# Latent attention: rotary partners by a lane shuffle, and the first half of the tokens begun inside the causal attention's output products

## The chip, the cores and the metric

The kernel runs on one core of one Trainium2 chip. The metric is device microseconds of one execution; the number given is the median of several runs. Engines are named as the profile names them: PE (TensorE matmul), PEld (its weight load), DVE (VectorE), ACT (ScalarE), POOL (GpSimd) and SP (SyncE, which issues the transfers).

## The reference

A decoder of two layers on 4 x 256 tokens of width 256, float32, with a layernorm after each of six sublayers (A to F in the kernel). The change lies in the fifth, a latent attention with rotary position parts, and touches the end of the fourth, a causal attention with 16 heads of 128:

```
z   = softmax(causal(q k^T / sqrt(128))) v
out = sum over heads of z[h] @ W_O[h]                     # "output products"

kv_c = kv @ W_kvc;  q_c = q @ W_dq                        # 64 and 96 wide
q_rope = rope(q_c @ W_qr);  k_rope = rope(kv_c @ W_kr)    # 64 per head
score = (q_nope . k_nope + q_rope . k_rope) / sqrt(192), banded by token ids
out = softmax(score) v, joined over heads, @ W_o
rope(x1, x2) = (x1 cos - x2 sin, x1 sin + x2 cos)
```

The kernel folds W_uk into the query weights, so that a head's query is 64 "absorbed" values beside 64 rotary ones, and folds W_uv into the output weights.

## The kernel before, in words

All stages are written out by hand, one instruction stream per engine, ordered by semaphores. Each engine works through its stream in order; a wait holds all that stands behind it on that engine.

**Stage D, causal attention.** Sixteen heads of four score blocks. The output products, `mm(i, out)`, run per tile of 128 tokens (eight tiles): 16 matmuls of 256 columns, one per head, into one PSUM bank. Tiles 0 and 1 run inside the last head; the others in `tail_pe`, which issues mm(i), then `turn(i-2)` (two transposes of the normalised tile into bank 4 or 5). DVE adds the residual and takes the statistics (`stats`), POOL the power -1/2, DVE normalises (`norm`), ACT copies the transposed tile to `xT` (`tail_act`). Two hooks, `ahead(0)` before turn(6) and `ahead(1)` before turn(7), let PE do work of the next stage.

**Stage E, latent attention.** `e_latent(n)` makes the 96-wide latent query of half n of the tokens (512 columns). Eight pairs of heads follow. For one pair, PE makes six "chunks" (matmuls of 96 x 128 by 512 columns): per half of the tokens the rotary query, its partner (the same query with the two halves of each head swapped, made by a second, swapped copy of the weights `wqr`), and the absorbed query, which ACT copies to `QA` and `QB` (`absorbed`). DVE multiplies the first chunk by cos and the second by sin out of PSUM (`rope`) and adds them into QA and QB (`add`, two instructions of 64 partitions). POOL only copies the weights of pair p+2 (`weights`).

A pair has eight units u = 0..7 (two score blocks of 256 columns). In unit u PE issues `score` of the unit two ahead, one chunk of the next pair (u < 6), `values` of the unit before (even u only), and `turn`, four transposes of the probabilities. DVE finds the maximum (`unit_max`), ACT exponentiates (`unit_exp`), DVE normalises (`norm`, two TENSOR_SCALAR), PE transposes, ACT copies to `PT`. The first pair's six chunks stand alone ahead of the loop, before its first two scores; pair 7 has no next pair (`look` false). DVE does a `rope` in u = 0, 1, 3, 4 and an `add` in u = 2, 5; ACT does `absorbed` in u = 2 and 5.

Of the kernel before, what the change touches and what calls it, by code (L numbers as in the profile page):

```python
# [57 lines left out]
def decoder(nc, t):  # L58

    with ExitStack() as ctx:  # L60
# [80 lines left out]
        wqr = sb("wqr", [QC, 2, PAIRS, P])  # L141
# [3 lines left out]
        wE = [sb(f"wE{i}", [QC, 3, P]) for i in range(2)]  # L145
# [72 lines left out]
        for n in ("k_neg ld_const ld_ctok ld_x ld_wqk ld_A ld_ctx ld_fold ld_C ld_E ld_D0 ld_D1 ld_woD ld_F ld_wF out_st "  # L218
# [7 lines left out]
                  "e_qc e_qcs e_w e_pj e_dv e_ab e_sum e_half e_s e_mx e_ex e_n e_nd e_tr e_pt e_pv e_z "  # L226
# [42 lines left out]
        def tail_dve(dve, st, residual, ob=(0, 1, 2, 3)):  # L269
# [31 lines left out]
        def tail_act(act, st):  # L301
# [919 lines left out]
        def stage_d_pe(pe):  # L1221
# [68 lines left out]
            def ahead(part):  # L1290
                if part == 0:
                    e_latent(pe, 0)
# [3 lines left out]
        def stage_d_act(act):  # L1296
# [29 lines left out]
            tail_act(act, "D")  # L1326

        def stage_d_dve(dve):
# [50 lines left out]
            tail_dve(dve, "D", residual)  # L1379
# [10 lines left out]

        def e_latent(pe, n):
# [594 lines left out]
```

## Time and profile before

| | |
|---|---|
| median of 3 runs | 928.94 us (928.47 to 929.35) |
| the profiled execution's own time | 925.41 us |
| its span, first to last instruction | 923.6 us |
| PE, DVE, ACT, POOL busy, share of the span | 94%, 63%, 45%, 9% |
| mean granted TensorE clock | 0.991 of full speed |
| stage D's products in the tail | 577.95 to 620.51 us |
| stage E, first latent product to the first of its output products in the tail | 620.55 to about 791 us |

The profile is of one execution. Times within it are us from its first instruction; the span is shorter than the execution's time by what lies around it. A float32 matmul stands in the trace as two instructions.

### The profile page before, as it was taken

Reading aid. Unit: us, or ns where it says so; the run is one execution under the profiler, and the core shown is the slowest. Engines: PE = TensorE matmul, PEld = TensorE weight load, DVE = VectorE, ACT = ScalarE, POOL = GpSimd, SP = SyncE. Lnnn points to the kernel's source line nnn. Section 1 sums busy time; section 2 is a strip of 40 time slices with the busy share of each in tenths; the row PEclk is TensorE's granted clock in tenths of the full one; section 3 lists DMA queues with packets and bytes.
Section 4 is the critical chain, followed back from the end, with each engine's and each line's share of the span. In section 5 each row is a group of like instructions: output and inputs, shape, how many; then the busy total and the mean of one; then the engine's idle time right before and its main releaser. Section 6 shows DMA issues by size and latency. Waiting matters only on the chain.

```text
span 923.6 us, 14786 instructions
## 1 busy us (share of the span) xinstructions
PE 870.4 (94%) x5008; PEld 585.7 (63%) x5008; DVE 583.4 (63%) x1946; ACT 413.7 (45%) x1031; POOL 84.9 (9%) x147
## 2 busy tenths in 40 slices
PE   5799888898999999999999999999999999999996
PEld 4444545454477777677777688884666666784553
DVE  4588797987744554545454453227888888556766
ACT  2466565656312444444444342005677777323221
POOL 1000111101015600000000000110000000110101
PEclk9899999999999999999999999999999999999998
DMA  9500000000030100001001000002000000000000
GB/s 319 229 2 2 1 1 1 1 2 24 1 126 1 35 18 27 25 17 34 17 17 34 17 0 1 1 27 88 1 1 0 0 0 0 1 1 1 12 12 23
DMA packets 8637, 25.83 MB, mean 28 GB/s; under 512 B 1840, under 2 KB 4272, under 8 KB 7600
## 3 DMA queue, kind: packets, MB, share of 16 engines
q1 hardware_dynamic: 8592, 25.23, 7.7%
q8 instruction: 28, 0.46, 0.2%
q14 instruction: 17, 0.14, 0.1%
HBM read 24.18 MB, written 1.05 MB: 27 GB/s over the span
## 4 chain that ended last, share of the span: by engine, by line
PE 81%; DVE 13%; ACT 3%; issue 1%; DMA 1%; POOL 0%; SPq 0%; POOLq 0%; DVEq 0%; ACTq 0%
PE bank L1211 12%; PE bank L1642 8%; PE bank L1217 6%; PE bank L1257 6%; PE bank L1424 5%; PE bank L554 5%; PE bank L1412 4%; DVE rope_t L766 4%; PE bank L1441 4%; PE bank L1432 3%; PE bank L1448 3%; PE bank L1137 3%; PE bank L1249 3%; PE bank L1235 3%; PE bank L1241 2%; PE bank L1114 2%
## 5 line engine op out<-in xcount | busy, mean ns | idle before, releaser
L1211 PE MATMUL bank<-xT,wD 128*128 128x512 f32 x256 | 120.1, 593 | 1.1 <-ACT att L1300 1.1
L766 DVE TENSOR_REDUCE rope_t<-bank 128x2 f32<-128x512 f32 x128 | 83.2, 685 | 29.4 <-PE bank L546 29.2
L721 ACT ACTIVATE att<-bank 128x1024 f32<-128x1024 f32 x64 | 65.6, 1025 | 68.1 <-PE bank L554 68.1
L1360 DVE COPY big<-bank 128x256 f32 (+1 forms) x64 | 27.2, 425 | 103.5 <-PE bank L1250 103.3
L1307 ACT ACTIVATE E<-E,nmax 128x128 f32<-128x128 f32 (+1 forms) x128 | 57.1, 447 | 77.3 <-DVE nmax L1343 77.3
L1642 PE MATMUL bank<-big,xT 128*128 128x512 f32 x160 | 72.6, 596 | 0.0
L1211 PEld LDWEIGHTS bank<-xT,wD 128*128 128x128 f32 x256 | 46.2, 190 | 34.4 <-issue 31.6
L1424 PE MATMUL bank<-keys,att 128*128 128x256 f32 x256 | 65.8, 380 | 0.7 <-DVE nmax L1541 0.7
L1323 ACT COPY PT<-bank 128x384 f32<-128x384 f32 x64 | 30.6, 478 | 78.3 <-PE bank L1241 78.3
L554 PE MATMUL bank<-E,PT 32*128 32x256 f32 x352 | 52.0, 410 | 12.8 <-DVE rope_t L766 5.9
L1217 PEld LDWEIGHTS bank<-wD,xT 128*128 128x128 f32 x512 | 62.0, 192 | 2.0 <-issue 0.5
L1217 PE MATMUL bank<-wD,xT 128*128 128x128 f32 x512 | 62.2, 275 | 0.0
L554 PEld LDWEIGHTS bank<-E,PT 32*128 32x128 f32 x352 | 33.5, 190 | 36.8 <-issue 25.0
L1257 PE MATMUL bank<-woD,big 128*128 128x256 f32 x256 | 56.6, 379 | 0.0
L305 ACT COPY xT<-bank 128x256 f32<-128x256 f32 x24 | 8.9, 372 | 106.3 <-PE bank L251 106.3
L296 POOL TENSOR_SCALAR vareps<-mv 128x1 f32<-128x1 f32 x32 | 8.9, 278 | 516.8 <-DVE mv L278 428.5
L1514 ACT COPY PT<-bank 128x512 f32<-128x512 f32 x64 | 37.2, 582 | 37.3 <-PE bank L1432 36.9
L1257 PEld LDWEIGHTS bank<-woD,big 128*128 128x128 f32 x256 | 48.0, 190 | 6.2
L546 PE MATMUL bank<-PT,E 32*128 32x256 f32 x352 | 49.7, 412 | 2.2 <-DVE rope_t L766 2.1
L1412 PE MATMUL bank<-att,wE 96*128 96x512 f32 x96 | 48.9, 595 | 1.1 <-ACT att L1487 0.7
L1642 PEld LDWEIGHTS bank<-big,xT 128*128 128x128 f32 x160 | 28.6, 190 | 29.6 <-issue 29.0
L1332 DVE COPY att<-bank 128x512 f32<-128x512 f32 x32 | 22.1, 691 | 39.4 <-PE bank L1211 39.4
(238 smaller groups left out, 1830.7 us busy)
## 6 DMA issues: line engine op xcount, KB each, us to landing
wD<-in_wD SPq DMA_DIRECT2D x16, 384.0 KB, 3.1
big<-in_wF SPq DMA_DIRECT2D x1, 2560.0 KB, 8.8
big<-in_woE SPq DMA_DIRECT2D x1, 2048.0 KB, 18.1
woD<-in_woD SPq DMA_DIRECT2D x1, 2048.0 KB, 9.0
xT<-in_xT SPq DMA_DIRECT2D x1, 1024.0 KB, 4.9
keys<-in_wqk SPq DMA_DIRECT2D x1, 1024.0 KB, 7.0
woD<-in_ctxtok SPq DMA_DIRECT2D x2, 512.0 KB, 9.2
big<-in_ctxT SPq DMA_DIRECT2D x1, 1024.0 KB, 9.7
```

The costliest lines, as they stand in the source:

```text
L546: return pe.matmul(bank[s_bank(n, jj)][:, (1 - w) * SEQ:(2 - w) * SEQ], QM[r % 3][rows, w, qt * P:(qt + 1) * P], KM[r % 3][rows, w, :], st ...
L554: return pe.matmul(bank[4 + jj][:, w * SEQ:(w + 1) * SEQ], KM[r % 3][rows, w, kt * P:(kt + 1) * P], QM[r % 3][rows, w, :], start=True, sto ...
L721: act.activation(et(r, kt)[:, pair * 1024:(pair + 1) * 1024], bank2[2][:, :], ACT.Exp).then_inc(S["a_ex"], 1)
L766: dve.tensor_reduce(mpad[r % 2][qt].rearrange("p (i d) -> p i d", d=HD0)[:, 2 * m:2 * m + 2, 0], bank[s_bank(n, jj)].rearrange("p (i n) -> ...
L1211: ins = pe.matmul(bk[:, :], wD[par][:, c % 2, k, :], xT[:, k, (c // 2) * 512:(c // 2) * 512 + 512], start=(k == 0), stop=(k == KD - 1))
L1217: ins = pe.matmul(bk[:, i * P:(i + 1) * P], xT[:, k, tt * P:(tt + 1) * P], wD[par][:, 2, k, :], start=(k == 0), stop=(k == KD - 1))
L1257: ins = pe.matmul(out, zT[:, h * TOK + i * P:h * TOK + (i + 1) * P], woD[:, h, :], start=(h == 0), stop=(h == HEADS - 1))
L1307: ins = act.activation(E2[b % 2][:, c], E2[b % 2][:, c], ACT.Exp, scale=-1.0, bias=nmax[:, b, s:s + 1], accum_out=sums[:, b, s:s + 1])
L1412: pe.matmul(bank[c % 2][:, :], wE[par][:, which, :], qc[:, n * 512:(n + 1) * 512], start=True, stop=True).then_inc(S["e_pj"], 1)
L1424: ins = pe.matmul(bank[2 + x][:, s * SEQ:(s + 1) * SEQ], q[par][:, tt * P:(tt + 1) * P], key[:, b * SEQ:(b + 1) * SEQ], start=True, stop=True)
L1514: act.copy(PT[u % 2][:, :], bank[4 + u % 2][:, :]).then_inc(S["e_pt"], 1)
L1642: ins = pe.matmul(bank[m % 4][:, :], xT[:, k, i * P:(i + 1) * P], wF[:, k, c * 512:(c + 1) * 512], start=(k == 0), stop=(k == KD - 1))
```

## The change

**The partner by shuffle.** The swapped weights go: a pair has four chunks (rotary and absorbed, per half), so `wqr` is half as large. The rotary lanes are reordered on the host so that a lane's partner is 16 lanes away in the same group of 32; DVE reads the rotary chunk from PSUM twice, once times cos and once by `stream_shuffle` with lanes i ^ 16. The product with sin and the two adds of pairs 1 to 7 move to POOL (`rotate`), each add behind a wait for a certain `norm` on DVE (`e_nd`). POOL's weight copies for pair p+2 follow behind these.

**Order.** Chunks stand in units 0, 1, 3 and 4; ACT's absorbed copies in units 2 and 4.

**The first half begins in stage D.** The latent product of half 0 is issued inside mm(6), behind its ninth matmul; the two chunks of pair 0, half 0, ahead of mm(7); scores 0 and 1 in the two `ahead` hooks. ACT's copies for them stand in `tail_act` behind tiles 3 and 4, DVE's rotation of half 0 (`e_rope_first`, all on DVE) between norm(5) and stats(7). Half 1 of pair 0 follows in unit 0 of the loop: latent product, two chunks, rotation on DVE, then the first chunk of pair 1. The first two weight copies on POOL move ahead of stage D's tail.

```diff
-        wqr = sb("wqr", [QC, 2, PAIRS, P])
+        wqr = sb("wqr", [QC, PAIRS, P])
...
-        wE = [sb(f"wE{i}", [QC, 3, P]) for i in range(2)]
+        wE = [sb(f"wE{i}", [QC, 2, P]) for i in range(2)]
...
+                if early and i == NT - 1:
+                    early()
...
+                if early:
+                    early(i)
...
@@ -1253,9 +1257,17 @@
             def mm(i, out):
                 pe.wait_ge(S["ld_woD"], 16)
                 pe.wait_ge(S["d_z"], 4 * (HEADS - 1) + i // 2 + 1)
+                if i == NT - 1:
+                    pe.wait_ge(tails["D"]["res"], NT - 2)
+                    e_chunk(pe, 0, 0, 0)
+                    e_chunk(pe, 0, 0, 1)
                 for h in range(HEADS):
                     ins = pe.matmul(out, zT[:, h * TOK + i * P:h * TOK + (i + 1) * P], woD[:, h, :],
                                     start=(h == 0), stop=(h == HEADS - 1))
+                    if i == NT - 2 and h == HEADS // 2:
+                        pe.wait_ge(tails["D"]["xt"], NT // 2)
+                        pe.wait_ge(tails["D"]["res"], NT - 3)
+                        e_latent(pe, 0)
                 return ins
...
             def ahead(part):
-                if part == 0:
-                    e_latent(pe, 0)
+                pe.wait_ge(tails["D"]["res"], NT - 1 + part)
+                e_score(pe, 0, 0, part, None)
...
+            def early(i):
+                if i == NT // 2 - 1:
+                    e_latent_act(act, 0)
+                if i == NT // 2:
+                    e_absorbed(act, 0, 0, 0)
+
+            tail_act(act, "D", early)
...
+            tail_dve(dve, "D", residual, early=lambda: e_rope_first(dve, 0))
...
+        def e_chunk(pe, p, par, c):
+
+            which, n = c % 2, c // 2
+            src, val = (("e_dv", 4 * p), ("e_ab", 2 * p), ("e_dv", 4 * p + 2), ("e_ab", 2 * p + 1))[c]
+            pe.wait_ge(S[src], val)
+            if c == 0:
+                pe.wait_ge(S["e_w"], p + 1)
+            if isinstance(p, int) and p == 0:
+                pe.wait_ge(S["e_qcs"], n + 1)
+            pe.matmul(bank[c % 2][:, :], wE[par][:, which, :], qc[:, n * 512:(n + 1) * 512],
+                      start=True, stop=True).then_inc(S["e_pj"], 1)
...
+        def e_latent_act(act, n):
+
+            act.wait_ge(S["e_qc"], n + 1)
+            act.copy(qc[:, n * 512:(n + 1) * 512], bank[n][0:QC, :]).then_inc(S["e_qcs"], 1)
+
+        def e_absorbed(act, p, par, n):
+
+            cs = slice(n * 512, (n + 1) * 512)
+            act.wait_ge(S["e_pj"], 4 * p + 2 * n + 2)
+            act.copy(QA[par][KVC:P, cs], bank[1][KVC:P, :])
+            act.copy(QB[par][0:KVC, cs], bank[1][0:KVC, :]).then_inc(S["e_ab"], 1)
+
+        def e_rope(dve, p, n, w, wait):
+
+            if w == 0:
+                dve.wait_ge(S["e_pj"], 4 * p + 2 * n + 1)
+                if wait is not None:
+                    dve.wait_ge(S["e_sum"], wait)
+                dve.tensor_tensor(ropeT[n][0].rearrange("p (r n) -> p r n", r=2),
+                                  bank[0].rearrange("p (r n) -> p r n", r=2),
+                                  bcast(cos_t, 2), ALU.mult).then_inc(S["e_dv"], 1)
+            else:
+                dve.stream_shuffle(ropeT[n][1], bank[0], [i ^ 16 for i in range(32)]).then_inc(S["e_dv"], 1)
+
+        def e_rope_first(dve, n):
+
+            c, t = slice(n * 512, (n + 1) * 512), ropeT[n][1].rearrange("p (r n) -> p r n", r=2)
+            if n == 0:
+                dve.wait_ge(S["k_pool"], 3 * NT + 2)
+            e_rope(dve, 0, n, 0, None)
+            e_rope(dve, 0, n, 1, None)
+            dve.wait_ge(S["e_dv"], 2 * n + 2)
+            dve.tensor_tensor(t, t, bcast(sin_t, 2), ALU.mult).then_inc(S["e_rs"], 1)
+            dve.wait_ge(S["e_rs"], n + 1)
+            dve.tensor_tensor(QA[0][0:KVC, c], ropeT[n][0][0:KVC, :], ropeT[n][1][0:KVC, :], ALU.add)
+            dve.tensor_tensor(QB[0][KVC:P, c], ropeT[n][0][KVC:P, :], ropeT[n][1][KVC:P, :], ALU.add).then_inc(S["e_sum"], 1)
...
-            qc = att[0:QC, 4096:5120]
             pe.wait_ge(tails["D"]["xt"], NT)
+            pe.wait_ge(S["e_ab"], 1)
             e_latent(pe, 1)
...
-            pe.wait_ge(S["e_qcs"], 2)
-            for c in range(6):
-                chunk(0, 0, c)
-            score(0, 0, 0, None)
-            score(0, 0, 1, None)
-
...
-                    if look and u < 6:
-                        chunk(p + 1, 1 - par, u)
+                    if first and u == 0:
+                        chunk(0, 0, 2)
+                        chunk(0, 0, 3)
+                    elif look and u in (0, 1, 3, 4):
+                        chunk(p + 1, 1 - par, u - u // 3)
                     if u % 2 == 0 and (u > 0 or not first):
                         values(n - 1, (u // 2 + 3) % 4)
                     turn(n, u)
+                    if first and u == 0:
+                        chunk(1, 1, 0)
...
             unit_exp(0, 0)
+            e_latent_act(act, 1)
+            e_absorbed(act, 0, 0, 1)
...
-                    if look and u in (2, 5):
-                        absorbed(p + 1, 1 - par, u // 3)
+                    if look and u in (2, 4):
+                        e_absorbed(act, p + 1, 1 - par, u // 3)
...
-            def rope(p, par, c, wait):
-                n, w = c // 3, c % 3
-                dve.wait_ge(S["e_pj"], 6 * p + c + 1)
-                if wait is not None:
-                    dve.wait_ge(S["e_sum"], wait)
-                dve.tensor_tensor(ropeT[n][w][:, :].rearrange("p (r n) -> p r n", r=2),
-                                  bank[c % 2][:, :].rearrange("p (r n) -> p r n", r=2),
...
-            def add(p, par, n):
-                c = slice(n * 512, (n + 1) * 512)
-                dve.wait_ge(S["e_dv"], 4 * p + 2 * n + 2)
-                dve.tensor_tensor(QA[par][0:KVC, c], ropeT[n][0][0:KVC, :], ropeT[n][1][0:KVC, :], ALU.add)
-                dve.tensor_tensor(QB[par][KVC:P, c], ropeT[n][0][KVC:P, :], ropeT[n][1][KVC:P, :],
-                                  ALU.add).then_inc(S["e_sum"], 1)
...
-            for c in (0, 1, 3, 4):
-                rope(0, 0, c, None)
-                if c in (1, 4):
-                    add(0, 0, c // 3)
-            dve.wait_ge(S["k_pool"], 3 * NT + 2)
...
+                    if first and u == 0:
+                        e_rope_first(dve, 1)
                     if look and u in (0, 1, 3, 4):
-                        rope(p + 1, 1 - par, u, 2 * p + u // 3 + 1)
-                    if look and u in (2, 5):
-                        add(p + 1, 1 - par, u // 3)
+                        e_rope(dve, p + 1, u // 3, u % 3, 2 * p + u // 3 + 1)
...
+        def e_weights(pool, p, par):
+
+            if not isinstance(p, int) or p >= 2:
+                pool.wait_ge(S["e_pj"], 4 * (p - 1))
+            pool.tensor_copy(wE[par][:, 0, :], wqr[:, ds(p, 1), :].rearrange("p a n -> p (a n)"))
+            pool.tensor_copy(wE[par][:, 1, :], aW[:, ds(p, 1), :].rearrange("p a n -> p (a n)")).then_inc(S["e_w"], 1)
+            pool.wait_ge(S["e_w"], p + 1)
...
-            def weights(p, par):
-                if not isinstance(p, int) or p >= 2:
-                    pool.wait_ge(S["e_pj"], 6 * (p - 1))
-                pool.tensor_copy(wE[par][:, 0:2, :], wqr[:, :, ds(p, 1), :].rearrange("p w a n -> p w (a n)"))
-                pool.tensor_copy(wE[par][:, 2, :], aW[:, ds(p, 1), :].rearrange("p a n -> p (a n)")).then_inc(S["e_w"], 1)
-                pool.wait_ge(S["e_w"], p + 1)
-
-            pool.wait_ge(S["f_as"], 2)
-            weights(0, 0)
-            weights(1, 1)
+            def sines(p, n):
+
+                t = ropeT[n][1].rearrange("p (r n) -> p r n", r=2)
+                pool.wait_ge(S["e_dv"], 4 * p + 2 * n + 2)
+                pool.tensor_tensor(t, t, bcast(sin_t, 2), ALU.mult).then_inc(S["e_rs"], 1)
+                pool.wait_ge(S["e_rs"], 2 * p + n + 1)
+
+            def add(p, par, n):
+
+                c = slice(n * 512, (n + 1) * 512)
+                pool.wait_ge(S["e_nd"], 8 * p - 5 + 3 * n)
+                pool.tensor_tensor(QA[par][0:KVC, c], ropeT[n][0][0:KVC, :], ropeT[n][1][0:KVC, :],
+                                   ALU.add).then_inc(S["e_half"], 1)
+                pool.wait_ge(S["e_half"], 2 * p + n - 1)
+                pool.wait_ge(S["e_nd"], 8 * p - 4 + 3 * n)
+                pool.tensor_tensor(QB[par][KVC:P, c], ropeT[n][0][KVC:P, :], ropeT[n][1][KVC:P, :],
+                                   ALU.add).then_inc(S["e_sum"], 1)
+                pool.wait_ge(S["e_sum"], 2 * p + n + 1)
+
+            def rotate(p, par):
+                for n in range(2):
+                    sines(p, n)
+                    add(p, par, n)
+
             with pool.Fori(0, PAIRS // 2 - 1) as r:
                 for x in range(2):
-                    weights(2 * r + 2 + x, x)
+                    rotate(2 * r + 1 + x, 1 - x)
+                    e_weights(pool, 2 * r + 2 + x, x)
+            rotate(PAIRS - 1, 1)
...
+            pool.wait_ge(S["f_as"], 2)
+            e_weights(pool, 0, 0)
+            e_weights(pool, 1, 1)
...
+    order = np.arange(ROPE).reshape(2, 2, HD0).transpose(1, 0, 2).reshape(-1)
+    lanes = np.concatenate([order, ROPE + order])
...
     qr = i["L1_xattn_W_qr"]
-    a["wqr"] = c(np.stack([qr, swap(qr)], 1).reshape(QC, 2, PAIRS, P))
+    a["wqr"] = c(qr.reshape(QC, PAIRS, P)[:, :, lanes])
```

`e_score` is the former `score`, unchanged.

## Rows read from the trace of the kernel before

**Rows 1.** Page, part 4: the chain that ended last, share by engine

```profile
PE 81%; DVE 13%; ACT 3%; issue 1%; DMA 1%; POOL 0%; SPq 0%; POOLq 0%; DVEq 0%; ACTq 0%
```

**Rows 2.** Windows: one pair (pitch of POOL's weight copies), and the band's stretch

```profile
core 0: us, PE busy (x) PEld busy (x) DVE busy (x) ACT busy (x) POOL busy (x), PEclk, DMA share, GB/s
692.52:713.28 20.76, 20.32 (x111) 13.12 (x110) 18.16 (x77) 15.02 (x45) 0.78 (x2) 1.00 0.00 0
292.00:316.00 24.00, 22.95 (x125) 16.67 (x124) 10.18 (x45) 10.52 (x30) 22.02 (x23) 1.00 0.06 17
```

**Rows 3.** Timeline of PE in one pair (start, us, what)

```profile
692.18 0.60 PE L1432 MATMUL bank<-ident,E 128*128 128x128 f32 x4
692.62 1.03 PE L1424 MATMUL bank<-keys,att 128*128 128x256 f32 x4
694.09 1.08 PE L1441 MATMUL bank<-PT,kvtok 128*64 128x256 f32 x8 [0.44 <-ACT PT L1514]
695.10 0.66 PE L1432 MATMUL bank<-ident,csg 128*128 128x128 f32 x4
...
696.46 0.60 PE L1432 MATMUL bank<-ident,csg 128*128 128x128 f32 x4
...
699.73 0.66 PE L1432 MATMUL bank<-ident,E 128*128 128x128 f32 x4
700.23 1.03 PE L1424 MATMUL bank<-keys,att 128*128 128x256 f32 x4
701.09 1.02 PE L1412 MATMUL bank<-att,wE 96*128 96x512 f32 x2
701.95 0.60 PE L1432 MATMUL bank<-ident,E 128*128 128x128 f32 x4
...
705.23 0.66 PE L1432 MATMUL bank<-ident,csg 128*128 128x128 f32 x4
```

**Rows 4.** Timeline of ACT in the same pair, unit 5

```profile
692.38 0.58 ACT L1492 COPY att<-bank 64x512 f32<-64x512 f32 x1 [0.15 <-PE bank L1412]
...
692.98 0.58 ACT L1493 COPY att<-bank 64x512 f32<-64x512 f32 x1
...
693.46 0.58 ACT L1514 COPY PT<-bank 128x512 f32<-128x512 f32 x1
```

**Rows 5.** Groups by line, whole span (count, busy us, mean ns, idle before)

```profile
L1525 DVE TENSOR_TENSOR rope_t<-bank,sin_t 128x512 f32<-128x512 f32 x16 | 11.1, 692 | 5.6 <-PE bank L1412 5.6
L1533 DVE TENSOR_TENSOR att<-rope_t 64x512 f32<-64x512 f32 x16 | 11.1, 695 | 0.2
L788 DVE STREAM_TRANSPOSE rope_t<-rope_t 128x512 f32<-128x512 f32 x16 | 11.2, 701 | 0.3 <-ACT rope_t L703 0.3
L1599 POOL TENSOR_TENSOR band<-rope_t 128x256 bf16<-128x256 f32 x8 | 5.8, 725 | 0.7
L1596 POOL TENSOR_SCALAR rope_t<-kidx,segf 128x256 f32<-128x256 f32 x16 | 18.6, 1160 | 1.5
L1607 POOL COPY wE<-aW 96x128 f32 x6 | 2.2, 365 | 0.0
```

**Rows 6.** DVE's normalising in stage D: beside the band's POOL work, then without

```profile
L1351 DVE TENSOR_SCALAR E<-E,rec 128x128 f32<-128x128 f32 x4 | 1.5, 372 | 0.1
...
L1351 DVE TENSOR_SCALAR E<-E,rec 128x128 f32<-128x128 f32 x5 | 1.4, 286 | 0.2
```

**Rows 7.** Timeline of PE from stage D into the first pair

```profile
620.34 0.38 PE L251 MATMUL bank<-ident,xtok 128*128 128x128 f32 x2
620.55 1.88 PE L1394 MATMUL bank<-xT,wdq 128*96 128x512 f32 x4
622.27 0.38 PE L251 MATMUL bank<-ident,xtok 128*128 128x128 f32 x2
623.20 0.44 PE L251 MATMUL bank<-ident,xtok 128*128 128x128 f32 x2 [0.55 <-DVE xtok L282]
624.10 1.96 PE L1394 MATMUL bank<-xT,wdq 128*96 128x512 f32 x4 [0.46 <-ACT xT L305]
...
637.35 0.66 PE L1432 MATMUL bank<-ident,E 128*128 128x128 f32 x4
...
645.19 0.60 PE L1432 MATMUL bank<-ident,csg 128*128 128x128 f32 x4
```

**Rows 8.** Chain in time: four and 32 instructions back to back

```profile
290.18 1.72 PE bank L1211 x4
...
613.59 6.92 PE bank L1257 x32
```

More of the change, by code:

```diff
@@ L267, in tail_pe, with tail_dve @@
             turn(NT - 1)
-        def tail_dve(dve, st, residual, ob=(0, 1, 2, 3)):
+        def tail_dve(dve, st, residual, ob=(0, 1, 2, 3), early=None):
             s = tails[st]
@@ L299, in tail_pool, with tail_act @@
                                    ALU.pow).then_inc(s["rs"], 1)
-        def tail_act(act, st):
+        def tail_act(act, st, early=None):
             s = tails[st]
@@ new lines, in e_score @@
+        def e_score(pe, p, par, u, n):
+            b, x = u // 2, u % 2
+            pe.wait_ge(S["e_ab"], 2 * p + b // 2 + 1)
+            pe.wait_ge(S["e_sum"], 2 * p + b // 2 + 1)
+            if n is not None:
+                pe.wait_ge(S["e_mx"], n)
+            q, key = (QA, keyA) if x == 0 else (QB, keyB)
+            for s in range(2):
+                tt = 2 * b + s
+                ins = pe.matmul(bank[2 + x][:, s * SEQ:(s + 1) * SEQ], q[par][:, tt * P:(tt + 1) * P],
+                                key[:, b * SEQ:(b + 1) * SEQ], start=True, stop=True)
+            ins.then_inc(S["e_s"], 1)
@@ L1415, in score @@
-            def score(p, par, u, n):
-                b, x = u // 2, u % 2
-                pe.wait_ge(S["e_ab"], 2 * p + b // 2 + 1)
-                pe.wait_ge(S["e_sum"], 2 * p + b // 2 + 1)
-                if n is not None:
-                    pe.wait_ge(S["e_mx"], n)
-                q, key = (QA, keyA) if x == 0 else (QB, keyB)
-                for s in range(2):
-                    tt = 2 * b + s
-                    ins = pe.matmul(bank[2 + x][:, s * SEQ:(s + 1) * SEQ], q[par][:, tt * P:(tt + 1) * P],
-                                    key[:, b * SEQ:(b + 1) * SEQ], start=True, stop=True)
-                ins.then_inc(S["e_s"], 1)
+                e_chunk(pe, p, par, c)
@@ L1483, in stage_e_act @@
         def stage_e_act(act):
-            qc = att[0:QC, 4096:5120]
-            for n in range(2):
-                act.wait_ge(S["e_qc"], n + 1)
-                act.copy(qc[:, n * 512:(n + 1) * 512], bank[n][0:QC, :]).then_inc(S["e_qcs"], 1)
-            def absorbed(p, par, n):
-                c, cs = 3 * n + 2, slice(n * 512, (n + 1) * 512)
-                act.wait_ge(S["e_pj"], 6 * p + c + 1)
-                act.copy(QA[par][KVC:P, cs], bank[c % 2][KVC:P, :])
-                act.copy(QB[par][0:KVC, cs], bank[c % 2][0:KVC, :]).then_inc(S["e_ab"], 1)
             def unit_exp(n, u):
@@ L1500, in unit_exp @@
                 ins.then_inc(S["e_ex"], 1)
-            absorbed(0, 0, 0)
-            absorbed(0, 0, 1)
             unit_exp(0, 0)
+            e_latent_act(act, 1)
+            e_absorbed(act, 0, 0, 1)
             def body(p, par, first, look):
@@ L1917, in layout @@
     half = ROPE // 2
+    order = np.arange(ROPE).reshape(2, 2, HD0).transpose(1, 0, 2).reshape(-1)
+    lanes = np.concatenate([order, ROPE + order])
     inv = (f(1.0) / np.power(f(10000.0), np.arange(half, dtype=f) / f(half))).astype(f)
     ang = (np.arange(SEQ, dtype=f)[None, :] * inv[:, None]).astype(f)
-    a["cos"] = c(np.tile(np.cos(ang).astype(f), (4, 1)))
+    a["cos"] = c(np.tile(np.cos(ang).astype(f), (4, 1))[lanes])
     sn = np.sin(ang).astype(f)
-    a["sin"] = c(np.concatenate([-sn, sn, -sn, sn], 0))
+    a["sin"] = c(np.concatenate([-sn, sn, -sn, sn], 0)[lanes])
     w = np.stack([np.stack([i["L0_attn_q1_w"], i["L0_attn_q2_w"]]), np.stack([i["L0_attn_k1_w"], i["L0_attn_k2_w"]])])
```

17 lines of the change are left out of this document (4 added, 13 removed).

## The prediction

> **What bounds the kernel now.** I read the chain first: PE holds 81% of it, DVE 13% [rows 1]. So for the stage that is changed the question is whether PE is full there too. The windows say yes: in one pair of the latent attention, 20.76 us from one weight copy of POOL to the next, PE is busy 20.32 us, DVE 18.16 and ACT 15.02, POOL 0.78 [rows 2]. The timeline of PE in that pair shows how the 20.76 are made [rows 3]. The reader can take the distance between the four-transpose groups (L1432) as a unit: 699.73 to 701.95 is 2.22 us (score, chunk, transposes); 701.95 to 705.23 is 3.28 (with the values); units 3 to 5 repeat 2.22, 3.27 and 2.22; unit 6, without a chunk but with values, is 2.92; unit 7, score and transposes only, 1.36; unit 0 is 3.27. They sum to 20.76. Inside a unit everything stands back to back but for one place: the values of unit 6 wait 0.44 us for ACT's copy to PT [rows 3]. The copy is late because the two absorbed copies of unit 5 run ahead of it: 692.38 to 693.46, then PT [rows 4]. So a pair is 20.3 us of PE work and 0.44 us of waiting, and DVE and ACT have room.
>
> Where the causal attention hands over, it is otherwise. The last output product ends at 613.59 + 6.92 = 620.51 [rows 8], and the fourth transpose group of the first pair (unit 3) starts at 645.19 [rows 7]: 24.7 us in which PE waits for the norms, the latent copy, the chunks' rotation and the first softmax in turn.
>
> **The change, part by part.**
>
> *Chunks.* Four instructions of 512 columns take 1.72 us back to back [rows 8], so a chunk, two such instructions, is 0.86 us; the distance from chunk to next group, 701.09 to 701.95, says the same [rows 3]. Two of six go in each of eight pairs. Pairs 1 to 6 of the loop each prepare the next pair, so six full pair pitches lose 2 x 0.86 = 1.72 us of PE work. The other four of the sixteen belong to pairs 0 and 1 and fall into the handover and the first pair, counted below.
>
> *The wait in unit 6.* ACT's second absorbed copy moves from unit 5 to unit 4, behind a chunk of the same unit; in that unit the values and transposes, some 1.4 us, stand between the chunk and the copy to PT, which covers the 1.16 us of the two copies. Of the 0.44 us I count a part as saved only: with unit 5 now chunkless (1.36 us instead of 2.22), ACT and DVE must follow three short units in a row (5, 6 and 7: 1.36 + 2.41 + 1.36 = 5.1 us). DVE's load per unit is (18.16 - 8 x 0.69) / 8 = 1.6 us, 4.8 us for the three, and it has a shuffle left over from unit 4: about even, so a new short wait is likely. I take 0.25 us for it.
>
> *DVE.* It loses a sin product and two adds per half (0.69 us each [rows 5]) and gains a shuffle of 128 x 512 out of PSUM. No row shows a shuffle. Below, it can cost no less than the same product out of PSUM, 0.69; above, a second pass as long as the first, 1.4. The transposing stream of the same size, 0.70, is the nearest [rows 5], so 0.7. DVE falls from 18.16 to 18.16 - 8 x 0.69 + 4 x 0.69 = 15.4 us a pair, under PE's 18.6; at 1.4 a shuffle it is 16.8, still under.
>
> *POOL.* It gains per half a product of 128 x 512 and two adds of 64 x 512: six instructions a pair. The nearest row is its two-input add of 128 x 256, 0.725 us [rows 5]; twice the columns cost at least that, at most twice it, 1.45, unless float32 output is dearer. The row of the one-input, two-operation form (1.16 for 256 columns) gives 2.3 as an upper bound. I take 1.4: some 8.4 us a pair, and with the two weight copies (0.37 each) about 9.2 of 18.8. The work is not on PE's path as long as it is in time. Half 0: its shuffle is in unit 1, its adds follow the norms of units 2 and 3, and the first score that needs them is issued in unit 6; half 1's is needed in unit 2 of the next pair. Both have over 3 us.
>
> *DVE beside POOL.* POOL now runs beside DVE's normalising for half of the time. While the band was built POOL was busy 22.0 of 24 us [rows 2], and the normalising instruction took 372 ns instead of 286 [rows 6]: 0.09 us more each, with instructions of POOL that last 1.16 us. With about six meetings a pair this is some 0.5 us of DVE, which has 3 us free; where the norm is the last thing that PE waits for (units 2, 5 and 7) a part of it shows. I take 0.05 us on PE. The bounds are none and, by full blocking, about 1.5 us (rival A).
>
> A pair after: 20.76 - 0.44 - 1.72 + 0.25 + 0.05 = 18.9 us, so 1.9 us less, six times: **11.4 us**.
>
> *Handover.* Moved into stage D's full stretch are the latent product of half 0 (1.72 us) and two chunks (1.72): the last output product ends at 623.95 instead of 620.51. What used to hide the latent product, the wait between transposes 5 and 6 (1.93 us from 620.34 to 622.27 [rows 7]), now takes score 0 (0.86). Relative to the end of the products nothing that DVE and POOL do for the norms moves, because DVE's early rotation (5 x 0.7 = 3.5 us) ends inside mm(7), 6.9 us long, and stats(7) waits for mm(7) anyway. So transposes 7 come 2.69 us after the products as before: 626.7 (score 1 of 0.86 fits into the 0.93 us ahead of it). The second latent product is 0.90 later, as from 623.20 to 624.10: 627.6 to 629.3. Score 2 to 630.2, chunk 2 to 631.1 (its copy by ACT, 0.6, is under score 2), chunk 3 to 632.0, transposes of unit 0 to 632.4. Here DVE becomes the path: chunk 2's product and shuffle end at 632.8, then pair 1's first chunk, score 3 and second chunk take PE to 635.4, while DVE does sin, two adds and pair 1's cos (4 x 0.7) to 635.7 and unit 1's maximum and norm (1.6) to 637.3; transposes 1 go then. PE's score 4 and values take it to 639.6, DVE's shuffle and unit 2 (0.7 + 1.6) to 639.6; transposes 2 to 640.1, score 5 and a chunk (1.72), transposes 3 at 641.8. Before: 645.19 [rows 7]. **3.4 us** less, and the three chunks that pair 1 has had by then leave one to come instead of two: another **0.86**. Rounding, 4.2 us, give or take 1.
>
> *Small things.* POOL's first two weight copies move to a time when POOL is idle, before the products; the weight transfer is half as long, at the start, and no engine waits for it. The transfer of the last stage's weights is issued by SP after the last output product, 3.4 us later; it is needed some 200 us later. All nothing.
>
> Sum: 11.4 + 4.2 = 15.6 us. The profiled execution, 925.41, would be 909.8 and its span 908.0; the runs' median stands 3.5 above that execution, so 928.94 - 15.6 = **913.3**.
>
> **Rivals.**
>
> *A: POOL and DVE block each other.* If a POOL instruction of 1.4 us that is under way holds the normalising until it ends, the meetings are: the two sin products, which start behind a shuffle and so before the next norm (0.5 us each), and the adds of half 1 and half 0 that reach into the next norm (0.5 at two or three of four). Some 1.3 to 1.7 us a pair show on PE, since units 2, 5 and 7 have little slack. Six times 1.5 eats 9 of the 11.4: about 922. Against it: the 0.09 us of [rows 6], where POOL's instructions were 1.16 us long and a full wait would have averaged half of that. The rule that would have it so is in the Trainium skill, "SBUF — State Buffer", Who interferes with whom: VectorE's two-port modes and GpSimd share a port pair by an exclusive lock, and the loser "fully blocks". By that rule the sum would be A's 922, by the row 913; the trace before does not agree with a full block, but it shows no long two-input POOL instruction. 0.16.
>
> *B: POOL is late at the pair's end.* The weights of pair p+2 follow the last add, which waits for norm 6 of pair p; from there 1.4 + 2 x 0.37 and some 0.2 of waits are 2.3 us, and PE wants the chunk after transposes 6, unit 7 and a score, about 0.5 + 1.36 + 0.86 = 2.7. It is the tightest wait of the new order. With adds of 2.3 us it is late by 0.5 each pair: 3 us in all, 916. 0.10.
>
> *C, the other side: the block with slow POOL instructions.* With full blocking and 2.3 us an instruction, each of six holds a norm by over 1 us; a pair gains some 4.5 us of waiting and becomes 23.2, six times 2.4 more than before, less 4.2 from the handover: 939. It decides from about 1.8 us an instruction on, at full blocking only. 0.04.
>
> *D: the pairs do not get shorter*, because ACT and DVE turn out to set the pitch once PE has less to do. Then only the handover's 4.2 us remain: 924.7. Against it, 15.0 and 15.4 us of load beside 18.6. 0.05.
>
> **How the numbers follow.** The forecast, 911 to 916, has 0.62: its ends are a pair of 18.6 (no waits, 6 x 0.3 = 1.8 better) and one of 19.3. With B and the lower part of A, 911 to 920 holds 8 in 10; above it lie the rest of A, C and D, below it 0.03 for a handover that packs better. About 0.2% (1.9 us) is what a measurement of this kernel can tell from no change. Faster: forecast, A, B, D and the fast end, less a few hundredths for errors that I have not seen: 0.93. Slower 0.05, same 0.02.
>
> **What the profile after would show.** Chunk matmuls x64 instead of x96. A pair pitch of 18.7 to 19.2 us; over 20 would be A. PE in unit 6 with no wait, or a shorter one, for PT, and units of 2.41, 1.36, 2.41 and 1.36 us where there were 3.28, 2.22, 2.92 and 1.36. POOL about 70 us busier, its products and adds between 1.1 and 1.5 us; two and above speaks for B or C. The normalising L1551 (350 ns before) below 450 ns on average. The last output product ending near 624, transposes of unit 3 near 642. It is wrong if PE waits long for DVE's norm in units 2, 5 and 7, or for POOL's weights in unit 0.

## The result, and the profile after

The changed kernel takes 911.63 us (median of four runs, 911.46 to 913.09), the kernel before on the same chip 928.75 (928.47 to 929.35): a ratio of 0.982, 95% interval 0.980 to 0.984. The profiled execution after took 913.09 us with a span of 911.3; the one before, 925.41.

First the page of the kernel after, busy times and chain by engine:

```profile
PE 860.9 (94%) x4976; PEld 581.8 (64%) x4976; DVE 573.9 (63%) x1936; ACT 411.8 (45%) x1031; POOL 136.3 (15%) x189
...
PE 79%; DVE 15%; issue 2%; ACT 2%; DMA 1%; SPq 0%; POOL 0%; DVEq 0%; POOLq 0%; ACTq 0%
```

PE keeps its 94% of a shorter span, and the chain stays with it [rows 1]. POOL has 0% of the chain. Next the windows of one pair after, again from POOL's weight copy to the next, beside [rows 2]:

```profile
core 0: us, PE busy (x) PEld busy (x) DVE busy (x) ACT busy (x) POOL busy (x), PEclk, DMA share, GB/s
...
690.43:709.30 18.87, 18.78 (x106) 12.28 (x105) 16.60 (x75) 14.76 (x45) 8.21 (x8) 1.00 0.00 0
```

The copies before and behind it stand at 671.61 and 728.14, so three pairs average 18.84 us; 18.9 was predicted. PE counts as busy for all but 0.09 us, but a matmul's end in the profile is modelled: the wait of 0.25 us found below hides partly in it. POOL has 8.2 us (9.2 predicted), DVE 16.6 instead of the 15.4 predicted. The timeline of PE shows the units, read as in [rows 3]:

```profile
691.02 0.60 PE L1498 MATMUL bank<-ident,csg 128*128 128x128 f32 x4
...
694.34 0.66 PE L1498 MATMUL bank<-ident,E 128*128 128x128 f32 x4
...
696.56 0.60 PE L1498 MATMUL bank<-ident,E 128*128 128x128 f32 x4
...
698.97 0.66 PE L1498 MATMUL bank<-ident,csg 128*128 128x128 f32 x4
...
701.19 0.60 PE L1498 MATMUL bank<-ident,csg 128*128 128x128 f32 x4
...
704.47 0.66 PE L1498 MATMUL bank<-ident,E 128*128 128x128 f32 x4
...
706.08 0.66 PE L1498 MATMUL bank<-ident,E 128*128 128x128 f32 x4
...
708.54 0.66 PE L1498 MATMUL bank<-ident,csg 128*128 128x128 f32 x4
...
709.90 0.27 PE L1498 MATMUL bank<-ident,csg 128*128 128x128 f32 x1
```

Units 0 to 7 are 3.32, 2.22, 2.41, 2.22, 3.28, 1.61, 2.46 and 1.36 us. Units 2 and 5 have lost their chunk, unit 6 its wait for PT. Unit 5 should be 1.36; the missing 0.25 us is the one wait of any size left in the pair, and the predicted new wait had just that size. Its cause is another; the groups by line (640 to 770 us) and the timeline of DVE, POOL and PE around unit 5 show it:

```profile
L1589 DVE TENSOR_SCALAR csg<-csg,rec 128x256 f32<-128x256 f32 x56 | 24.7, 481 | 1.0
...
L1589 DVE TENSOR_SCALAR E<-E,rec 128x256 f32<-128x256 f32 x57 | 20.2, 394 | 1.0
...
L1648 POOL TENSOR_TENSOR rope_t<-rope_t,sin_t 128x512 f32<-128x512 f32 x14 | 17.8, 1270 | 64.6 <-DVE rope_t L1467 64.6
L1659 POOL TENSOR_TENSOR att<-rope_t 64x512 f32<-64x512 f32 x14 | 17.8, 1270 | 7.1 <-DVE csg L1589 7.1
...
L1467 DVE STREAM_SHUFFLE rope_t<-bank 128x512 f32<-128x512 f32 x14 | 10.2, 731 | 0.0
```
```profile
702.98 0.62 DVE L1589 TENSOR_SCALAR E<-E,rec 128x256 f32<-128x256 f32 x2
...
704.33 1.27 POOL L1648 TENSOR_TENSOR rope_t<-rope_t,sin_t 128x512 f32<-128x512 f32 x1 [2.83 <-DVE rope_t L1467]
...
704.51 0.42 DVE L1579 CUSTOM_DVE_ANT_0 csg<-bank,band 128x256 f32<-128x256 f32 x1
...
705.05 0.97 DVE L1589 TENSOR_SCALAR E<-E,rec 128x256 f32<-128x256 f32 x2
...
706.07 0.42 PEld L1498 LDWEIGHTS bank<-ident,E 128*128 128x128 f32 x4 [0.49 <-DVE E L1589]
...
706.10 1.26 POOL L1655 TENSOR_TENSOR att<-rope_t 64x512 f32<-64x512 f32 x1 [0.49 <-DVE E L1589]
...
707.16 0.62 DVE L1589 TENSOR_SCALAR csg<-csg,rec 128x256 f32<-128x256 f32 x2
```

An undisturbed norm takes 0.62 us. The one at 705.05 begins while POOL's sin product (704.33 to 705.60) is under way and ends at 706.02, 0.42 us behind POOL. PE's transposes of unit 5, whose weights are loaded at 706.07, have then waited for it. From 670 to 770 us 26 norms begin beside such an instruction and end later than it, and all 26 end 0.41 or 0.42 us behind it: DVE waits for POOL's whole instruction. Five of eight norms in a pair meet one. Four of them lose about 0.34 us each, 1.4 us of DVE; the fifth begins 0.2 us before POOL's end and loses nothing. Only the one in unit 5 is then what PE waits for. The DVE instructions that read PSUM and meet POOL are not held: the maximum (L1579) takes 0.42 us inside POOL's instruction, at 704.51, and outside one alike (56 and 34 of them from 665 to 770 us).

Now the handover, in the timeline of PE after, beside [rows 7]:

```profile
580.80 3.40 PE L1265 MATMUL bank<-woD,big 128*128 128x256 f32 x15
...
618.15 1.88 PE L1428 MATMUL bank<-att,wE 96*128 96x512 f32 x4
619.87 7.07 PE L1265 MATMUL bank<-woD,big 128*128 128x256 f32 x32
626.78 0.38 PE L251 MATMUL bank<-ident,xtok 128*128 128x128 f32 x2
...
640.06 0.66 PE L1498 MATMUL bank<-ident,E 128*128 128x128 f32 x4 [1.45 <-DVE E L1589]
...
644.75 0.60 PE L1498 MATMUL bank<-ident,csg 128*128 128x128 f32 x4
...
778.35 3.62 PE L1514 MATMUL bank<-uW,big 128*128 128x256 f32 x16
```

The marks themselves missed: transposes of unit 3 at 644.75, not 642, and the products ended near 626.8, not 624. But everything here stands 3.0 us later, for a reason ahead of the change. The timeline of PE before and after, in stages that the change does not touch:

```profile
13.02 3.72 PE L537 MATMUL bank<-wvA,xT 128*128 128x256 f32 x16 [0.98 <-DMA neglam<-in_neglam]
...
213.79 5.20 PE L911 MATMUL bank<-woA,big 128*128 128x256 f32 x16 [2.54 <-DVE big L802]
...
577.79 6.42 PE L1257 MATMUL bank<-woD,big 128*128 128x256 f32 x29
...
791.33 3.62 PE L1448 MATMUL bank<-uW,big 128*128 128x256 f32 x16
```
```profile
13.04 5.46 PE L541 MATMUL bank<-wvA,xT 128*128 128x256 f32 x16 [1.06 <-DMA neglam<-in_neglam]
...
215.27 6.71 PE L915 MATMUL bank<-woA,big 128*128 128x256 f32 x16 [2.54 <-DVE big L806]
```

The same matmuls took 3.72 and then 5.46 us, 5.20 and then 6.71. So I measure in a stretch from stage D's products in the tail to the first output product of stage E: 577.79 to 791.33 is 213.54 us before, 580.80 to 778.35 is 197.55 after (the chain's 577.95 ahead is the same start, read from another view). **The stretch lost 15.99 us; 15.6 was the sum.** Up to unit 3's transposes it is 645.19 - 577.79 = 67.40 before and 63.95 after, 3.45 less (3.4 predicted). From there to unit 3 of pair 6 (769.71 before, 757.73 after) six pairs lose 11.54 (11.4 predicted), and the rest up to the output product loses 1.00 (0.86 predicted). The profiled executions differ by 12.3, which is 15.99 less the 3.0 ahead of the stretch and 0.7 behind it; the medians differ by 17.1, since the median of before lies 3.3 above its profiled execution and that of after 1.5 below its own.

### The profile page after: what moved, and what is told of

The parts are those of the page before. It is cut to its first block, busy times and chain, and to the rows that moved or that the text cites. A ratio compares the mean times of both kernels' runs of the same rounds, so it can differ in the third digit from the quotient of the medians.

```text
span 911.3 us, 14768 instructions
## 1 busy us (share of the span) xinstructions
PE 860.9 (94%) x4976; PEld 581.8 (64%) x4976; DVE 573.9 (63%) x1936; ACT 411.8 (45%) x1031; POOL 136.3 (15%) x189
## 4 chain that ended last, share of the span: by engine, by line
PE 79%; DVE 15%; issue 2%; ACT 2%; DMA 1%; SPq 0%; POOL 0%; DVEq 0%; POOLq 0%; ACTq 0%
PE bank L1215 12%; PE bank L1699 8%; PE bank L1221 6%; PE bank L1265 6%; PE bank L1441 5%; PE bank L558 5%; DVE rope_t L770 4%; PE bank L1514 3%; PE bank L1498 3%; PE bank L1141 3%; PE bank L1253 3%; PE bank L1507 3%; PE bank L1239 3%; PE bank L1428 2%; PE bank L1245 2%
## 5 line engine op out<-in xcount | busy, mean ns | idle before, releaser
L1441 PEld LDWEIGHTS bank<-keys,att 128*128 128x128 f32 x256 | 43.8, 190 | 4.3 <-issue 1.0
```

What stands on the lines that cost most here:

```text
L1441: ins = pe.matmul(bank[2 + x][:, s * SEQ:(s + 1) * SEQ], q[par][:, tt * P:(tt + 1) * P], key[:, b * SEQ:(b + 1) * SEQ], start=True, stop=True)
```

## The experiments

"Stretch" is the one above; differences are against 197.55. The kernel before measured 927.15 beside the first four runs, 927.34 beside the next four, 927.56 beside the last four; each ratio is against that.

**e1: what a chunk costs.** The rotary chunk is issued twice, in pairs 1 to 7.

```diff
+            if which == 0 and not (isinstance(p, int) and p == 0):
+                pe.matmul(bank[c % 2][:, :], wE[par][:, which, :], qc[:, n * 512:(n + 1) * 512], start=True, stop=True)
             pe.matmul(bank[c % 2][:, :], wE[par][:, which, :], qc[:, n * 512:(n + 1) * 512],
```

> The rotary chunk of every half of pairs 1 to 7 is issued twice into the same bank, so that PE does the work of six chunks again (14 more chunks) while everything else of the change stays; the result is unchanged. Theory (PE's chunks set the pair): 0.86 us for each, two a pair, so a pair of 18.84 + 1.72 = 20.5 us and about 911.6 + 6 x 1.7 + 0.9 = 922.7. Rival (the pairs got shorter because DVE was relieved of two adds and a product): PE has room for the added matmuls and the time stays within 3 us of 911.6.

Measured: 922.23 us, ratio 0.996 (0.994 to 0.997); stretch 208.73, 11.18 more, or 0.80 for each of 14 chunks. Units 0 and 3, which hold the extra chunks, are 4.13 to 4.21 and 3.08 us, 0.86 to 0.89 longer. What PE no longer does is the gain of the pairs.

**e2: without the early start.** Pair 0's chunks, scores and rotation stand ahead of the loop again. The edit for PE is shown; ACT's and DVE's order goes back with it.

```diff
-                if i == NT - 1:
-                    pe.wait_ge(tails["D"]["res"], NT - 2)
-                    e_chunk(pe, 0, 0, 0)
-                    e_chunk(pe, 0, 0, 1)
...
-                    if i == NT - 2 and h == HEADS // 2:
-                        pe.wait_ge(tails["D"]["xt"], NT // 2)
-                        pe.wait_ge(tails["D"]["res"], NT - 3)
-                        e_latent(pe, 0)
...
+            for c in range(4):
+                chunk(0, 0, c)
+            score(0, 0, 0, None)
+            score(0, 0, 1, None)
```

> The early start is undone: the latent product, the chunks, the rotation, the copies and the first two scores of half 0 stand after the products again, as before the change; four chunks a pair, the shuffle and POOL's work stay. Theory: the pairs keep 18.8 us and only the way from the products to the fourth transpose group gets longer, by something under the 3.3 us that it lost, since two of its six chunks stay away: about 911.6 + 2.5 = 914. Rival (what is moved into the full stretch costs there what it saves behind): 911.6 within 0.7.

Measured: 916.20 us, ratio 0.988 (0.986 to 0.990), longer than expected; stretch 202.10, 4.55 more, all of it up to unit 3's transposes (68.47 instead of 63.95). That is also 1.07 longer than before's 67.40, so without the early start the handover would have grown. Two things stand in its trace. Cos, shuffle, sin and two adds of either half are ten instructions in a row on DVE ahead of the first softmax, 7.0 us from first to last, where before had eight in 6.5. And PE, having waited 2.47 us for DVE's maximum, ran at the lower clock:

```profile
637.60 1.37 PE L1433 MATMUL bank<-keys,att 128*128 128x256 f32 x4 [2.47 <-DVE nmax L1573]
638.76 1.91 PE L1420 MATMUL bank<-att,wE 96*128 96x512 f32 x2
```
```profile
638.50:641.50 3.00, 3.00 (x9) 1.77 (x8) 1.57 (x6) 1.06 (x5) 0.00 (x0) 0.50 0.00 0
```

The granted clock is 0.50 here, the level of 1.2 GHz; the profiles of before and after show 1.00 in their handovers. A chunk takes 1.91 instead of 1.02 us. By the starts of chunk, transposes and next score, 638.76, 640.47 and 641.32, where full clock has 0.86 and 0.49 between them, I estimate 1.2 us for it. So the early start is worth 4.5 us in this comparison, but how the 1.07 divides between DVE's longer row and PE's clock is not shown.

**e3 and e10: the product and the adds stay on DVE**, in one block in units 2 and 5 (e3), or one at a time in units 2, 3, 4, 6, 7 and 0 (e10). POOL keeps the weight copies only.

```diff
+                    if look and u in (2, 5):
+                        e_rotate_dve(dve, p + 1, 1 - par, u // 3)
...
-                    rotate(2 * r + 1 + x, 1 - x)
                     e_weights(pool, 2 * r + 2 + x, x)
```

> The sin product and the two adds of pairs 1 to 7 go back to DVE, into units 2 and 5; POOL only copies weights. Shuffle, four chunks and early start stay. DVE gets 6 x 0.69 = 4.1 us a pair more and loses the waits for POOL (four norms of 0.95 us instead of 0.62, 1.3 us): 16.6 + 4.1 - 1.3 = 19.4 of busy time against PE's 18.6. Theory (PE sets the pair as long as DVE stays below it): DVE becomes the bound, a pair of 19.4 to 20.2, so 911.6 + 6 x (0.6 to 1.4) = 915 to 920. Rival (where the rotation is done does not matter, only the chunks do): 911.6 within 1, or faster because no norm waits for POOL any more.

> As e3_rotate_on_dve, but the six instructions of a pair stand one by one in units 2, 3, 4, 6, 7 and 0 instead of three in a row in units 2 and 5. Theory (e3's pair of 20.9 us is DVE's 19.6 us of work plus the waits behind the two blocks of 2.1 us): a pair of 19.4 to 19.9, so 911.6 + 6 x 0.6 to 1.1 = 915 to 918. Rival (the work itself, with DVE full, sets 20.9): as e3, about 924.

Measured: 924.40 us (ratio 0.997, 0.996 to 0.998) and 921.51 (0.993, 0.991 to 0.994); both longer than expected. Windows of four pairs, of e3 and then of e10:

```profile
660.00:735.00 75.00, 68.69 (x378) 43.71 (x377) 70.35 (x290) 54.80 (x161) 2.11 (x8) 1.00 0.00 1
```
```profile
660.00:735.00 75.00, 69.83 (x389) 44.83 (x387) 71.39 (x300) 56.41 (x165) 2.50 (x8) 1.00 0.00 1
```

DVE is busy for 94 and 95% and PE for 92 and 93%, and what PE waits for in these windows is DVE's norm, 6.2 us of idle time in e3 and 5.1 in e10: the bound has moved to DVE. Pairs are 20.5 to 20.9 us in e3 and 20.0 to 20.6 in e10, near the 20.76 of before, so spreading the block gives back little. By the stretch (210.52 and 207.82) removing the chunks without relieving DVE, early start included, would have given 3 to 6 us of the 16; the handover is 2.41 and 3.45 of that.

**e4: POOL's adds at once**, without the waits for `e_nd`.

```diff
-                pool.wait_ge(S["e_nd"], 8 * p - 5 + 3 * n)
...
-                pool.wait_ge(S["e_nd"], 8 * p - 4 + 3 * n)
```

> POOL's two adds no longer wait for a norm of DVE; they follow the sin product at once. In the changed kernel's trace every norm that meets a POOL instruction ends 0.42 us after that instruction's end, so DVE seems to wait for POOL's whole instruction. Theory A (full block): three POOL instructions of 1.27 us in a row hold one norm after the other, each TENSOR_SCALAR on its own, norms of 1.5 us and more appear in units 2 and 5, and a pair becomes 0.3 to 1.5 us longer: 913.5 to 920. Theory B (they only slow each other a little, the waits are idle caution): norms below 1.0 us and a time within 0.7 of 911.6.

Measured: 923.97 us, ratio 0.998 (0.996 to 0.999); stretch 209.41, 11.86 more; pairs of 20.46 us. Its timeline around unit 5:

```profile
708.33 1.27 POOL L1648 TENSOR_TENSOR rope_t<-rope_t,sin_t 128x512 f32<-128x512 f32 x1 [4.22 <-DVE rope_t L1467]
...
709.04 2.05 DVE L1589 TENSOR_SCALAR E<-E,rec 128x256 f32<-128x256 f32 x2
709.68 1.26 POOL L1654 TENSOR_TENSOR att<-rope_t 64x512 f32<-64x512 f32 x1
...
711.14 0.66 PE L1498 MATMUL bank<-ident,E 128*128 128x128 f32 x4 [1.16 <-DVE E L1589]
```

One norm is caught by two POOL instructions in turn and lasts 2.05 us instead of 0.62; PE waits 1.16 us for it. This is rival A's block, dearer than A said. Placing the adds behind a norm is what keeps it off PE.

**e5: the absorbed copies late**, in unit 5 again instead of unit 4.

```diff
-                    if look and u in (2, 4):
+                    if look and u in (2, 5):
```

> ACT's second absorbed copy stands in unit 5 again, as before the change; all else stays. Theory: the copy to PT that unit 6's values need is late again by about the 0.44 us of before, in six full pairs and pair 0: 911.6 + 7 x (0.3 to 0.45) = 913.7 to 914.8. Rival (the stall in unit 5 that the change left already covers it): within 0.5 of 911.6.

Measured: 918.42 us, ratio 0.989 (0.988 to 0.991), longer than expected; stretch 204.04, 6.49 more; pairs of 19.76 us. The waits from 660 to 755 us, in total, times and longest:

```profile
PE bank L1507 <- ACT PT L1568: 4.3, 5, 0.9
```

The wait for PT that was 0.44 us [rows 3] is 0.86 on average here: with the chunk gone, unit 5 gives ACT less time. The move is worth 0.94 us a pair in the new order.

**e6 and e9: one-input copies in the place of POOL's product and adds**, to tell whether only an instruction with two inputs holds DVE; behind the norms (e6, shown), and without those waits (e9).

```diff
-                pool.tensor_tensor(t, t, bcast(sin_t, 2), ALU.mult).then_inc(S["e_rs"], 1)
+                pool.tensor_tensor(amx[:, 4:5], amx[:, 1:2], amx[:, 2:3], ALU.add)
+                pool.tensor_copy(t, t).then_inc(S["e_rs"], 1)
...
-                pool.tensor_tensor(QA[par][0:KVC, c], ropeT[n][0][0:KVC, :], ropeT[n][1][0:KVC, :],
-                                   ALU.add).then_inc(S["e_half"], 1)
+                pool.tensor_tensor(amx[0:KVC, 0:1], amx[0:KVC, 1:2], amx[0:KVC, 2:3], ALU.add)
+                pool.tensor_copy(QA[par][0:KVC, c], ropeT[n][0][0:KVC, :]).then_inc(S["e_half"], 1)
```

> POOL's sin product and adds of pairs 1 to 7 are replaced by one-input copies of the same shapes behind a tiny instruction that carries the wait; the sin part of the rotation is left out, so the queries are not the reference's. Theory (a two-input POOL instruction holds DVE's norm to its end, a one-input one does not, as beside the band before): norms back at 0.62 to 0.75 us, unit 5 without its wait of 0.25 us, a pair of 18.6: about 911.6 - 1.5 = 910. Rival (any POOL instruction holds the norm): norms that meet POOL stay 0.3 us longer, and the time stays within 0.7 of 911.6 unless the copies are shorter.

> As e6_one_input (the sin part of the rotation is left out, so the queries are not the reference's), and the copies of POOL follow each other at once, without waiting for a norm, so that they run right across DVE's norms of units 2 and 5. Theory A (only a two-input POOL instruction holds the norm): norms of 0.62 to 0.75 us, a pair of 18.6, time as e6, 909.8 within 0.7. Theory B (every POOL instruction holds it until its end): norms that meet the copies of 0.61 us are 0.9 us and longer and end 0.4 us after a copy's end, and unit 5 is longer than 1.36 us.

Measured: 909.84 us (ratio 0.981, 0.979 to 0.982) and 909.34 (0.979, 0.978 to 0.981); pairs of 18.56 us in both. In e6 the copies, 0.61 us long, are over, or within 0.04 us of their end, when the next norm begins, so it decides nothing. In e9 the times look as if copies did not hold DVE. The timeline of e9 says otherwise:

```profile
713.00 0.61 POOL L1649 COPY rope_t<-rope_t 128x512 f32<-128x512 f32 x1
713.58 0.62 DVE L1589 TENSOR_SCALAR csg<-csg,rec 128x256 f32<-128x256 f32 x2
...
713.93 0.73 POOL L1657 COPY att<-rope_t 64x512 f32<-64x512 f32 x1
...
714.87 0.61 POOL L1660 COPY att<-rope_t 64x512 f32<-64x512 f32 x1
715.15 0.74 DVE L1589 TENSOR_SCALAR csg<-csg,rec 128x256 f32<-128x256 f32 x2
```

The last norm begins inside a copy that ends at 715.48 and itself ends at 715.89, 0.41 behind it, the same lag as behind a two-input instruction. The norm at 713.58 begins 0.03 us before a copy's end and loses nothing. The copy at 713.93, begun inside that norm, lasts 0.73 instead of 0.61: here POOL is the one held. So the two exclude each other with one input too, and it costs little because a copy is half as long. The theory that it takes two inputs falls.

**e7 and e12: half 1's sin product behind norm 5, its adds behind norms 6 and 7**, the weight copies ahead of both halves. e12 repeats e7 beside **e11**, the change as it is.

```diff
+                if n == 1:
+                    pool.wait_ge(S["e_nd"], 8 * p - 2)
                 pool.tensor_tensor(t, t, bcast(sin_t, 2), ALU.mult).then_inc(S["e_rs"], 1)
...
-                pool.wait_ge(S["e_nd"], 8 * p - 5 + 3 * n)
+                pool.wait_ge(S["e_nd"], 8 * p - 5 + 4 * n)
...
-                    rotate(2 * r + 1 + x, 1 - x)
                     e_weights(pool, 2 * r + 2 + x, x)
+                    rotate(2 * r + 1 + x, 1 - x)
```

> On POOL the weight copies come first in each pair, and half 1's sin product waits for the norm of unit 5, its adds for those of units 6 and 7; nothing else changes. Theory (the only wait of PE left in a pair, 0.25 us in unit 5, is the norm that waits for this sin product): a pair of 18.6, so 911.6 - 6 x 0.25 = 910.1. Rival (unit 5 is short because three short units follow each other, as the prediction had it): the wait stays and the time is within 0.5 of 911.6.

> The changed kernel itself, beside e12 on one chip: 911.6 within 1.5.

> The kernel of e7 beside the changed kernel on one chip. Theory: 1.5 to 1.8 us faster than e11 (a pair of 18.6 instead of 18.84, and a shorter fifth unit in pair 0). Rival: the difference of e7 was that of two chips or of the clock at the start, and both are within 0.5.

Measured: e7 909.69 us (ratio 0.980, 0.979 to 0.981), e12 910.50 (0.980, 0.979 to 0.982), e11 911.99 (0.982, 0.981 to 0.984). Stretches 195.84, 195.87 and, for e11, 197.62. The timeline of PE in e7, units 5 and 6:

```profile
703.81 0.66 PE L1498 MATMUL bank<-ident,E 128*128 128x128 f32 x4
...
705.17 0.60 PE L1498 MATMUL bank<-ident,E 128*128 128x128 f32 x4
...
707.62 0.66 PE L1498 MATMUL bank<-ident,csg 128*128 128x128 f32 x4
```

Unit 5 is 1.36 us. A pair of three short units in a row runs without any wait once POOL's product stands behind the norm. This version beats both kernels by its stretch (e12 is 1.8 us under e11 in the same comparison, e7 1.7 under after); by the whole time its interval overlaps that of e11, so the 1.5 us between the medians is not secured.

**e8: e7, and the first pair's half-1 adds on POOL**, to shorten DVE's row in the handover.

```diff
+            if n == 1:
+                return
             dve.wait_ge(S["e_rs"], n + 1)
...
+            c = slice(512, 1024)
+            pool.wait_ge(S["e_rs"], 2)
+            pool.tensor_tensor(QA[0][0:KVC, c], ropeT[1][0][0:KVC, :], ropeT[1][1][0:KVC, :], ALU.add).then_inc(S["e_half"], 1)
```

> As e7_sine_behind_norm, and in the first pair the two adds of half 1 go from DVE to POOL. Theory: besides the 1.5 us of e7 the wait of 1.45 us for DVE ahead of the first pair's second transposes shrinks by about 1.2, so 911.6 - 2.7 = 909. Rival: score 4 then waits for POOL's adds, which end later than DVE's did, and the first pair gains nothing: as e7.

Measured: 910.47 us, ratio 0.981 (0.980 to 0.982), not the 909 of the theory; stretch 195.72, no better than e7; to unit 3's transposes 63.48, 0.47 gained. The two adds, 1.26 us each from 635.74 on, reach to 638.34 and hold unit 1's norm (637.65, 1.10 us): the wait moves from DVE's adds to POOL's.

## Why the prediction was right, step by step

**Chunks: right.** 0.86 us each, as e1's units show (0.86 to 0.89), and a pair of 18.84 instead of 18.9.

**The wait in unit 6: right that the move frees it, too small in size.** I counted 0.44 saved and put most of it back. By e5 the move is worth 0.94 a pair, because the new order would have doubled the old wait.

**The new wait of 0.25: right size by luck, wrong cause.** I gave it to three short units in a row that ACT and DVE can't follow. Changes that keep the short units take it away (e7 and its repeat e12, e6 and e9: unit 5 at 1.36). It is half 1's sin product on POOL, which holds the norm of unit 5.

**DVE beside POOL, and rival A: the step that failed, though the sum held.** I read [rows 6] as evidence against a block: norms only 0.09 us longer beside POOL instructions of 1.16. That is true of that instruction, POOL's TENSOR_SCALAR with two operations, as the timeline of before shows in the band's stretch:

```profile
304.26 2.52 POOL L1596 TENSOR_SCALAR rope_t<-kidx,segf 128x256 f32<-128x256 f32 x2
...
305.99 0.29 DVE L1351 TENSOR_SCALAR E<-E,rec 128x128 f32<-128x128 f32 x1
306.19 0.35 DVE L1352 TENSOR_SCALAR E<-E,rec 128x256 f32<-128x256 f32 x1
```

Both parts of a norm are over by 306.54, inside POOL's second instruction, which ends at 306.78. POOL is the one that gives way: its two take 2.52 us here and 2.38 undisturbed. The mean of 372 ns also hides the single cases: the first parts of the four norms there took 0.43, 0.29, 0.47 and 0.30 us, and three of the four norms ended inside a POOL instruction. The change adds TENSOR_TENSOR, and for it all 26 meetings end at POOL's end plus 0.41 or 0.42; e9 shows the same of COPY. The Trainium skill, "SBUF — State Buffer", Who interferes with whom, has VectorE's two-port modes and GpSimd on a shared pair held for the whole instruction; these runs agree for TENSOR_TENSOR and COPY, and [rows 6] stays its exception; why that instruction differs is not shown. So A's mechanism is real while A's time, 922, is not that of the change: four norms of a pair are held, but three of them early enough in a unit that PE loses 0.05 us at most. DVE pays 1.4 us of its slack, which is about what lies between the 15.4 predicted and the 16.6 read. With the adds not placed, the price is 11.9 us (e4), and the kernel stands at 924.

**POOL and the shuffle: right.** 1.27 us an instruction (1.4 taken, bounds 0.725 to 2.3), the shuffle 0.73 (0.7 taken) with its mask load at 0.01. B and C did not come: the product and adds were not slow, and no wait of PE for POOL's weights shows in the pair. POOL as a whole grew by 51 us, from 84.9 to 136.3, not by the 70 that I gave as a sign; seven pairs of my own 8.4 would have been 59. I also overlooked a row: under rival A I wrote that the trace before shows no long two-input POOL instruction, and it has one of this very shape.

```profile
L426 POOL TENSOR_TENSOR big<-xtok,mulx 128x512 f32<-128x512 f32 x2 | 2.2, 1094 | 9.5 <-DVE mulx L977 9.5
```

It would have given 1.1 for the 1.4. It meets no norm, so it could not have decided rival A.

**D: did not come.** DVE sets the pitch only when POOL's six instructions are left on it (e3, e10).

**Handover: right.** 3.4 predicted, 3.45 measured; the path goes through DVE as worked out (PE's 1.45 us of waiting for the norm at 640.06). I did not see that the rest of the change, with its longer row on DVE, would by itself lengthen it by 1.1 us (e2, where PE also ran at the lower clock) and that the early start has to win 4.5.

**Sum.** 15.99 in the stretch against 15.6. The six pairs were rounded up: 6 x 1.86 is 11.2 and not 11.4, with 11.5 measured. What remains to the medians' 17.1 lies outside the stretch: the early matmuls, whose duration differs from one execution to the next. That the medians' remainder has this cause is argued from two profiled executions, not shown run by run.

## What to carry to other kernels

POOL's TENSOR_TENSOR and COPY held DVE's norm, which goes from SBUF to SBUF, to their end here, and left its maximum, which reads PSUM, alone. So place each piece of such work directly behind the DVE instruction that would be held, and check which unit's norm is the last thing that PE waits for. Taking work from the bounding engine pays in full only while the next engine has room: here DVE at 94% of its time ate 10 to 13 of 16 us. When two kernels differ in a late stage, compare a stretch that begins just ahead of it, since untouched early stages can differ by 3 us between two executions.

## What the hardware did that I had not expected

- POOL's TENSOR_TENSOR of 64 x 512 takes as long as that of 128 x 512, 1.27 us; a COPY of 128 or 64 x 512 takes 0.61.
- A norm that POOL's TENSOR_TENSOR or COPY holds ends 0.41 or 0.42 us behind its end, however early it began; those that began 0.2 us (TENSOR_TENSOR) or 0.03 us (COPY) before POOL's end lost nothing. POOL's COPY, begun inside a norm, grows from 0.61 to 0.73.
- The granted clock from 213 to 219 us, in a stage that both kernels share, was 0.72 in the one profiled execution and 0.63 in the other, a mean of stretches at 1.2 GHz (0.50 from 214.6 to 216.8 in both) and at 2.4, behind a stretch in which PE had waited 2.54 us for DVE; the 16 matmuls there took 5.20 and 6.71 us.
